# Spectra: polar work and mixing alternate every three blocks instead of every eight or nine

**Profiler page.** How to read it: one execution, slowest core, us unless ns; L and a number is a source line. 1 busy time by engine, 2 the same in 40 slices (tenths; PEclk the granted TensorE clock), 3 DMA queues, 4 the chain that set the end, 5 groups by cost and what they waited for, 6 DMA issues and landing times. The chain is left out here.

```text
span 7442.9 us, 113640 instructions
## 1 busy us (share of the span) xinstructions
PE 6268.6 (84%) x45126; PEld 3755.2 (50%) x45126; DVE 4002.6 (54%) x6814; ACT 2397.8 (32%) x4658; POOL 548.4 (7%) x941
## 2 busy tenths in 40 slices
PE   0889999999999857999988899989898988899533
PEld 0677788788788623455443454443454443444100
DVE  6678788788766613464144654144663154663222
ACT  0434444344344313543233322233332234332000
POOL 0000000000000010000110011100001100001100
PEclk9999999999999878999999899989899989899655
DMA  7989899899888594004956578955569955666788
GB/s 278 241 251 264 228 273 274 228 271 269 221 178 183 120 215 101 20 22 105 265 141 175 121 189 218 264 146 149 143 174 237 267 135 131 164 163 178 203 227 213
DMA packets 325341, 1421.67 MB, mean 191 GB/s; under 512 B 36308, under 2 KB 37108, under 8 KB 259188
## 3 DMA queue, kind: packets, MB, share of 16 engines
q1 hardware_dynamic: 222976, 960.31, 53.2%
q0 software_dynamic: 101056, 453.04, 19.2%
q10 hardware_dynamic: 820, 1.33, 0.0%
HBM read 911.23 MB, written 503.32 MB: 190 GB/s over the span
## 5 line engine op out<-in xcount | busy, mean ns | idle before, releaser
L435 PE MATMUL ps_y<-w_proj,x_tiles 64*128 64x192 f32 x12288 | 1141.7, 333 | 34.9 <-ACT x_tiles L505 32.0
L1200 PE MATMUL ps<-branches,w_conv 48*64 48x512 f32 x3072 | 551.0, 796 | 580.7 <-DMA branches<-r 402.8
L435 PEld LDWEIGHTS ps_y<-w_proj,x_tiles 64*128 64x128 f32 x12288 | 1016.3, 191 | 37.2 <-issue 37.0
L1543 DVE TENSOR_TENSOR x_out<-ps,x_out 128x1024 f32<-128x1024 f32 x384 | 469.6, 1223 | 865.1 <-PE ps L1200 864.9
L460 PEld LDWEIGHTS ps_o<-basis,z_basis 64*128 64x128 f32 x12288 | 743.4, 191 | 317.0 <-issue 314.8
L516 ACT ACTIVATE y_px<-ps_y 128x768 f32<-128x768 f32 x512 | 415.3, 811 | 1296.8 <-PE ps_y L435 1296.8
L460 PE MATMUL ps_o<-basis,z_basis 64*128 64x64 f32 x12288 | 814.9, 280 | 3.3 <-DVE x_rows L556 2.4
L505 ACT ACTIVATE x_tiles<-x_rows,minus_mean 128x256 f32<-128x256 f32 x1536 | 662.4, 497 | 29.6 <-DMA x_rows<-x 29.6
L546 DVE TENSOR_TENSOR z_basis<-ps_z,gain 128x768 f32<-128x768 f32 x512 | 486.6, 950 | 319.5 <-PE ps_z L447 294.1
L556 DVE TENSOR_TENSOR x_rows<-ps_o,x_rows 128x768 f32<-128x768 f32 x512 | 488.7, 955 | 169.3 <-PE ps_o L460 169.2
L1114 PE MATMUL ps<-plane,w_conv 64*64 64x512 f32 x3072 | 404.8, 662 | 180.1 <-DMA plane<-x 179.7
(11 more groups left out here) (155 smaller groups left out, 7256.3 us busy)
## 6 DMA issues: line engine op xcount, KB each, us to landing
x_rows<-x SPq DMA_DIRECT2D x128, 1536.0 KB, 17.4
x<-x_rows SPq DMA_DIRECT2D x128, 1536.0 KB, 16.1
plane<-x SPq DMA_DIRECT2D x256, 768.0 KB, 10.9
x_out<-x SPq DMA_DIRECT2D x256, 768.0 KB, 8.9
out<-x_out POOLq DMA_DIRECT2D x256, 768.0 KB, 8.4
stat_ring<-x POOLq DMA_DIRECT2D x96, 1536.0 KB, 13.9
stat_ring<-x SPq DMA_DIRECT2D x32, 1536.0 KB, 6.9
branches<-r SPq DMA_DIRECT2D x256, 192.0 KB, 9.4
```

The source lines that it names most:

```text
L435: ins = nc.tensor.matmul(y_ps[:, i, t * C:(t + 1) * C], xr[rows, slot, h, t * P:(t + 1) * P], k.w_proj[rows, n, h, :], start=(h == 0), sto ...
L1200: ins = mm(out_ps[b * 64:(b + 1) * 64, half, :], k.w2[rows, h, :], br[rows, slot, b, :], start=True, stop=True)
L1543: v.tensor_tensor(part, out_ps, part, ALU.add).then_inc(o_summed, 1)
```

**Old kernel.**

| | before |
|---|---|
| median of 3 runs | 7419.31 us |
| the profiled execution's own time | 7444.72 us |
| its span | 7442.9 us |
| PE busy | 6268.6 us (84%) |
| DVE busy | 4002.6 us (54%) |
| ACT busy | 2397.8 us (32%) |
| mean granted clock of PE | 0.914 |
| output matmul (L1200), busy / idle before it | 551.0 / 580.7 us, of the idle 402.8 waiting for the load of branches |

**Task.**

```python
x1 = c1x1(gn(x), conv1_w)                 # 48 channels: x_0, x_05, x_1 of 16 each
Fre = frft2d(x_05, 0.5)                   # 256x256 complex: the kernel's 32 "F" blocks
mag, pha = abs(Fre), angle(Fre)
mag_out = c1x1(c3x3(mag * mask1, mag_s_w, mag_s_b) * mask1
               + c1x1(mag * mask2, mag_f_w, mag_f_b) * mask2, mag_w, mag_b)
pha_out = c1x1(pha, pha_w, pha_b)
ifrft = abs(frft2d(complex(mag_out * cos(pha_out), mag_out * sin(pha_out)), -0.5))
fre = rfft2(x_1)                          # 129x256 complex: the kernel's 17 "R" blocks
mo, po = c1x1(abs(fre), conv_1_w, conv_1_b), c1x1(angle(fre), conv_1_w, conv_1_b)
x_1o = irfft2(complex(mo * cos(po), mo * sin(po)))
out = x + c1x1(concat([c1x1(x_0), ifrft, x_1o]), conv2_w)
```

**Change tried.** Only the group tables differ. F groups ended at block 10, 17, 26, 34, 42, 49 and now end at 4, 7, 10, 13, 17, 21, 24, 27, 30, 33, 36, 39, 42, 45, 49. M groups ended at 9, 17, 25, 33, 41, 49 and now end one block behind F, except at the ends of the two spectra: 3, 6, 9, 12, 17, 20, 23, ..., 44, 49. So there are 15 groups of each kind for an image in place of 6. The work of a block, the waits inside it, the rings, the slots and the shares of `out_points` are the same; the places of the output units follow from the new order.

```diff
-F_GROUPS = ((0, 10), (10, 17), (17, 26), (26, 34), (34, 42), (42, 49))
-M_GROUPS = ((0, 9), (9, 17), (17, 25), (25, 33), (33, 41), (41, 49))
-R_DONE = 1
+STEP = 3
+R_ENDS = [4, 7, 10, 13, N_R]
+F_ENDS = [N_R + 4 + STEP * g for g in range(9)] + [N_MIX]
+F_GROUPS = list(zip([0] + R_ENDS + F_ENDS[:-1], R_ENDS + F_ENDS))
+M_ENDS = [e if e in (N_R, N_MIX) else e - 1 for e in R_ENDS + F_ENDS]
+M_GROUPS = list(zip([0] + M_ENDS[:-1], M_ENDS))
+R_DONE = len(R_ENDS) - 1
```

**Estimate beforehand.** PE was taken to bound the spectra, so only idle time and the clock after it could move. Gains of 105 us less 54 us for group ends gave about -50 us: 7370 us, range 7300 to 7450.

**After the run.** Run time stayed within half a per cent, up by 0.43%.

The changed kernel took 7448.4 us (median of 9 runs, 7427.31 to 7475.06) against 7414.48 us (9 runs, 7406.81 to 7439.16): a ratio of 1.0043, 95% interval 1.0024 to 1.0061.

The account below looks back on a forecast made before the run.

Parts of the forecast that it names:

- the second term: Ends of F groups, DVE behind: near 6 us in about one turn in three, 54 us lost over three images.
- The gain from the loads: Output stripe loads in the spectra: half of 50.3 us of waits goes, 25 us an image; 105 us with cheaper matmuls.
- the matmuls after those waits: PE matmuls following stripe waits: about 2 us each at the lower clock saved, some 10 us an image.
- The prediction's own other side: Stripe waits stay, set by mean rate; 27 added turns cost 6 us each, +160 us, 7580 us; chance of slower 0.22.
- The row that the prediction took: F group's end: first output unit waited 2.75 us, ran 1.98 instead of 1.09; inverse transform 5.41 instead of some 3.6.
- The first image should change by nearly nothing: Spectra of the first image: it has no output, so its time should change by nearly nothing.
- The table loads: Additional ACT table loads at the turns: they lie in ACT's idle time, ACT being busy 17 of 32 us in F.

**Why the prediction was wrong.**

It forecast 7370 us, 50 us faster, as a gain of 105 us from better spread loads less 54 us for the ends of the added groups. The kernel became slower, 7448.4 against 7414.48 us. That the time still lies in the stated range, 7300 to 7450 us, is luck of a wide range: the direction and the size of the second term were wrong.

**The main cause.** Each time the work turns from polar blocks (column transforms on PE, then a chain of operations on DVE for magnitude and angle) to mixing, PE has its last column matmul behind it while DVE still has one or two polar chains to do, each with a reciprocal of 1.75 us. Everything that PE needs next stands behind them in DVE's stream: the output addition that frees the only pair of output banks, and the mixing operations that ACT's sines and copies wait for. The change raised the groups of an image from 6 to 15, and PE's waits for output additions from 90.0 to 146.2 us over the three images with output. That the chain is the cause is shown by shortening it in both kernels: with the reciprocal replaced by a multiplication the regrouping made the kernel 60 us faster (7318.67 against 7378.83 us), with it 34 us slower. (The edit shortens the chain of every block, not only of those at the turns.) That the order in DVE's stream matters is shown on the regrouped kernel alone: with nothing but the output additions put ahead of the polar chains it took 7423.78 us against 7425.4 us of the kernel before, so the loss was gone; what the same move gives the kernel before wasn't measured.

**The gain from the loads was right in its waits, wrong in its clock.** The prediction said that in turns of three the waits for output stripes would fall by 25 us an image. They fell by 59.6 us over the three images (181.0 to 121.4), 20 an image. It also said that the matmuls after those waits would be 10 us an image cheaper. They weren't: in the R stretches (17 blocks of the real transform) of the three images PE's busy time for the same matmuls rose from 661.7 to 679.4 us, with the granted clock at 0.89 in both. A few long waits had become more and shorter ones: those over 2 us went from 21 (125.9 us) to 30 (124.0 us). PE had half its clock for nearly as long (177.5 and 180.9 us), but where the long waits had covered much of that time, more of it now fell on running matmuls: 140.4 us instead of 104.9. At half speed that is 17.8 us more, which accounts for the growth. In the F stretches (32 blocks of the fractional transform) the busy time fell by only 1.8 us (1469.9 to 1468.1). Behind single waits the rows are mixed: behind the second 3.55 us wait for an addition in image 2's R stretch an output unit ran at 1.99 us instead of 1.09, as one did behind a wait of 9.9 us in the kernel before, and behind the first 3.55 us wait it ran at 1.09 us. What decides between the two wasn't tried.

**The cost of a turn was counted too rarely.** This is the step that failed: the term of 54 us for the ends of the groups. The prediction took the 2.75 us that one turn in F had cost, and let one turn in three pay it, those with an output unit in their last polar block, with slower matmuls up to near 6 us each. In the changed kernel every full turn of R had its wait (3.55, 3.55, 5.09, 3.55 us), also with the unit in the middle block, since DVE runs more than a block behind; most turns of F had one of 0.86 to 2.75 us. The waits for additions rose by 56.2 us over the three images (90.0 to 146.2), where a third of 27 turns at 2.75 us gives 25. The waits for loads and additions together therefore came out nearly even (-59.6 and +56.2 us), and the slower matmuls, 15.9 us of busy time over the spectra of the three images (2131.6 to 2147.5), made it a loss. The prediction's own other side, in which every added turn costs 6 us, came nearer in the turns and was wrong in that the loads would gain nothing.

**The turn was priced where it is cheapest.** The row that the prediction took came from F, where 3.7 us of mixing matmuls and transposes stand between the last column and the first output unit and hide most of DVE's delay. In R it is 1.1 us. Short groups in R alone cost 29 us (7454.84 against 7426.02), with 3 of the 9 added turns; in F alone 20 us (7445.75 against 7426.02), with 6.

**"The first image should change by nearly nothing" was wrong.** It has no output units, but ACT's sines wait for DVE too. Its R stretch grew by 7.8 us, with a turn of 4.8 us three times instead of once and a further one with waits of 3.04 and 0.89 us, while at the start of the spectrum less was lost than before; its F stretch shrank by 2.3 us.

**The table loads were judged rightly.** 108 more loads of 1.28 us lay on ACT in the changed kernel. With all table loads of the spectra taken out of both kernels, the kernel before took 7421.93 us against 7426.02 with them, and the regrouping still cost 41 us. The page "ScalarE: Activation LUTs" of the Trainium skill (What ACT_TABLE_LOAD costs) gives about 1283 ns for a load; the trace agrees, 1.28 us each. By the rule in its section Rules for kernel authors, to do all of one table set before switching, the change would lose on ACT. The runs here show no such loss; in the turn of image 0 that was read, ACT waits for DVE at just that point (2.61 us behind the sine's load).

**What stays open.** The stretches of convolution between the spectra were 7.2 us longer in the profiled execution of the change, 7.0 us of it as slower matmuls (PE busy 948.5 and 955.5 us). That isn't clear of how much these stretches vary: with the old groups the same stretches took 1115.0, 1111.1 (no table loads) and 1121.1 us (short chain), with the new ones 1122.2, and 1114.0 us with the additions ahead. How much the F turns cost isn't settled either: F stretches of 2028.0 us in the whole change, of 2044.5 us with short groups in F alone and of 2050.2 us in the whole change without table loads, with the same turns. That the waits for loads fall further with the short chain (198.3 to 110.9 us over images 1 to 3) fits additions that come earlier and so start the next store and load earlier, but this was only argued.

**What to carry to other kernels.**

Where engines walk through work of two kinds in turns, price a turn by what the slowest engine still has to do when the bounding engine has finished its part, and read that at the turn with the least work to hide it, not at a convenient one. Then look at what stands behind that rest in the slow engine's stream: an operation that only frees a buffer can often go ahead of the long chain. Finer alternation pays once the turn is cheap enough: here it brought 60 us with the short chain, and only broke even with the additions moved ahead.

**What the runs showed of the hardware that was not expected.**

Shorter waits gave no clock back. In the R stretches of images 1 to 3 the waits for loads and additions came to 134.9 us in 45 pieces before and to 134.5 us in 49 after, with the 13 for loads down from 90.1 to 50.8 us. The granted clock was 0.89 in both, and of the time at half clock 104.9 us fell on matmuls before and 140.4 us after. A long wait hides part of the slow time that it brings, and several short ones leave more of it to the matmuls.

In the turns of image 0, a wait of 2.42 us, five us behind one of 1.17 us, was followed by eight matmul records that took 5.40 us instead of 3.70; behind the 1.17 us they took 3.70. The length of a wait alone doesn't tell: of two waits of 3.55 us in image 2, one left the next output unit at 1.09 us and the other was followed by 1.99 us.
